# A preparation stage in another order, key maxima sent in one transfer, and the first low key parts on GpSimd

**Profiler page.** One profiled execution on the slowest core, in us unless ns is written; L12 is line 12 of the kernel. 1 busy time (PEld: TensorE's weight loads), 2 busy tenths in 40 slices (PEclk: granted clock), 3 DMA queues, 4 the chain that ended last, 5 costly groups with the idle time before them and its releaser, 6 DMA issues. The chain is left out here.

```text
span 480.6 us, 7779 instructions; the slowest of 8 cores (473.2 to 480.6 us)
## 1 busy us (share of the span) xinstructions
PE 405.2 (84%) x2541; PEld 289.6 (60%) x2541; DVE 335.7 (70%) x797; ACT 219.3 (46%) x463; POOL 251.6 (52%) x223
## 2 busy tenths in 40 slices
PE   1758596969995999999999989998998677887795
PEld 1536274747765767767667767676775334764485
DVE  7585989796869669855858957447002499769974
ACT  2552401341262325454333553353543378877964
POOL 7326000594336817849917959867897645114110
PEclk9997999997997999999999999999999789999999
DMA  7690694000055171046270064090471020001100
GB/s 200 133 204 5 142 208 109 1 0 2 2 120 110 31 159 41 1 99 133 56 162 16 2 131 101 15 206 12 97 232 24 1 57 0 1 2 33 25 0 18
DMA packets 23480, 34.76 MB, mean 72 GB/s; under 512 B 9820, under 2 KB 16486, under 8 KB 21776
## 3 DMA queue, kind: packets, MB, share of 16 engines
q1 hardware_dynamic: 22240, 33.67, 32.3%
q10 hardware_dynamic: 1200, 0.59, 0.5%
HBM read 10.64 MB, written 0.20 MB: 23 GB/s over the span
## 5 line engine op out<-in xcount | busy, mean ns | idle before, releaser
L850 POOL TENSOR_TENSOR psum<-psum,prs 128x712 f32<-128x712 f32 (+2 forms) x96 | 148.4, 1561 | 17.9 <-ACT prs L770 13.8
L770 ACT ACTIVATE prs<-ps 128x712 f32<-128x712 f32 (+2 forms) x128 | 89.1, 697 | 135.7 <-PE ps L624 121.6
L918 DVE TENSOR_REDUCE whole<-ps 128x1 f32<-128x768 f32 (+2 forms) x84 | 80.2, 955 | 34.5 <-PE ps L603 33.3
L847 POOL TENSOR_TENSOR psum<-prs 128x712 f32<-128x712 f32 x16 | 27.7, 1749 | 97.8 <-ACT prs L770 49.6
L622 PE MATMUL ps<-qp,kH 128*128 128x356 f32 (+1 forms) x128 | 46.9, 367 | 7.0 <-issue 2.8
L640 PE MATMUL ps<-prs,cN 128*32 128x356 f32 (+2 forms) x256 | 45.9, 443 | 1.8 <-POOL prs L836 1.7
L640 PE MATMUL ps<-prs,V 128*32 128x356 f32 (+2 forms) x256 | 45.9, 443 | 0.0
L623 PE MATMUL ps<-qp,kp 128*128 128x356 f32 (+1 forms) x128 | 41.1, 321 | 0.0
L624 PE MATMUL ps<-qp,kH 128*128 128x356 f32 (+1 forms) x128 | 41.1, 321 | 0.0
L622 PE MATMUL ps<-qp,kp 128*128 128x356 f32 (+1 forms) x128 | 41.1, 321 | 0.0
L623 PE MATMUL ps<-qp,kL 128*128 128x356 f32 (+1 forms) x128 | 41.1, 321 | 0.0
(11 more groups left out here) (276 smaller groups left out, 942.1 us busy)
## 6 DMA issues: line engine op xcount, KB each, us to landing
kp<-ks SPq DMA_DIRECT2D x48, 256.0 KB, 5.0
qp<-qs SPq DMA_DIRECT2D x32, 192.0 KB, 3.1
qp<-qs SPq DMA_DIRECT2D x32, 96.0 KB, 3.0
wqkv<-in_w_qkv SPq DMA_DIRECT2D x1, 1536.0 KB
f_vO<-f_vN SPq DMA_DIRECT2D x10, 128.0 KB, 2.3
cs<-in_cos_slots SPq DMA_DIRECT2D x4, 256.0 KB, 6.4
wk<-in_w_wink SPq DMA_DIRECT2D x1, 768.0 KB, 9.8
wselk<-in_w_selk SPq DMA_DIRECT2D x1, 768.0 KB, 9.7
```

Source lines behind the costliest of these rows:

```text
L770: act.activation(prs[:, n % NPR, :, lo:], pair(k)[:, :, lo:NQ], ACT.Exp).then_inc(free[k], 1)
L847: pool.tensor_tensor(psum[b][:, e, :, lo:], prs[:, nth(u, 0, e) % NPR, :, lo:], tile[:, :, lo:], ALU.add).then_inc(S(f"summed{e}"), 1)
L850: pool.tensor_tensor(psum[b][:, e, :, lo:], psum[b][:, e, :, lo:], tile[:, :, lo:], ALU.add).then_inc(S(f"summed{e}"), 1)
L918: dve.tensor_reduce(whole[:, n:n + 1], scores[:, 0:2 * w - P], AX.X, ALU.max).then_inc(S("open_keys"), 1)
```

**Starting point.**

| what | value |
|---|---|
| time, median of 3 (lowest to highest) | 483.21 us (482.76 to 484.09) |
| profiled execution: own time / span of its slowest core | 482.39 us / 480.6 us |
| spans of the 8 cores | 473.2 to 480.6 us, clock 0.957 to 0.967 |
| TensorE busy | 405.2 us, 84% |
| VectorE / ScalarE / GpSimd busy | 335.7 (70%) / 219.3 (46%) / 251.6 us (52%) |
| first product of the scores (S of the first pair) | 81.42 us |
| first step of the later layers on the chain of waits | 374.41 us |

**Computes.**

```python
nq = _rms(x @ w_cq, g_qnorm)
q = concat([nq @ w_dq_nope, rope(nq @ w_dq_rope)])       # 16 heads of 32 + 64
gate = softmax((x @ w_gate).mean(axis=1))
ckv = _rms(x @ w_ckv, g_kvnorm)                          # key and value latents
k1 = concat([ckv @ w_dk_nope, rope(x @ w_krope) / 16])
kw = rope_part(x @ w_wink); vw = x @ w_winv
a1 = attn(q, k1, ckv @ w_dv, causal=True)
a2 = attn(q, ks, vs)                                     # 32 selected tokens
a3 = attn(q, kw, vw, causal=True)
out = (g[0] * a1 + g[1] * a2 + g[2] * a3) @ w_proj
```

**Change tried.**

- SyncE: w_lat, w_winv and w_wink get semaphores of their own; the second half of x moves from ScalarE's queue to the middle of SyncE's; most weights (late_weights) are no longer waited for in preparation but where attention reads them.
- VectorE: the copies z and zq of the latents go; squares, rotations and scalings read PSUM; cN moves from GpSimd to VectorE; statistics and normalisation of the second half of x come last.
- TensorE: the latent products come before the weight transposes; two chains of values, odd and even, with their own semaphores.
- GpSimd: the clears of qp[0], kp[0] move from preparation to attention, where all four are now cleared; it makes the low key parts of quad 0 (kl of u = 0).
- Maxima: a tile of 24 rows, high part and a zero low part, is sent in one transfer in place of four of 3 rows.

```diff
-def prepare(nc, ins, K, late, ps, S):
+def prepare(nc, ins, K, late, ps, S, A):
-    EARLY = 6
+    EARLY = 4
...
         weights = [
-            *[(wq[0:QL, g, n, :]..., ins["w_q"]...) for g in range(QUADS) for n in range(3)],
-            *[(K["cs"][HALF * r:HALF * (r + 1)], ins["cos_slots"][0:HALF]) for r in range(4)],
+            *[(K["cs"][HALF * r:HALF * (r + 1)], ins["cos_slots"][0:HALF]) for r in range(4)], *query_weights(0),
             (K["res"][:], ins["x_own"].rearrange("(t p) c -> p t c", p=P)),
+        ]
+        later_weights = [
             (late["wproj4"][:], w_proj.rearrange("(g p) c -> p g c", p=P)),
-
+            *query_weights(1), *query_weights(2), *query_weights(3),
...
+            sp.dma_start(wlat[:], ins["w_lat"]).then_inc(S("wlat_loaded"), 16)
             for dst, src in small:
                 sp.dma_start(dst, src).then_inc(S("small_loaded"), 16)
-            for dst, src in first:
-                sp.dma_start(dst, src).then_inc(S("first_loaded"), 16)
+            sp.dma_start(wwinv[:], ins["w_winv"]).then_inc(S("wwinv_loaded"), 16)
+            sp.dma_start(wk[:], ins["w_wink"].rearrange("c h d -> c (h d)")).then_inc(S("wk_loaded"), 16)
+            for c in range(2, 4):
+                sp.dma_start(x[:, chunk(c), :], x_v[:, chunk(c), :]).then_inc(S(f"x_loaded{c}"), 16)
             for dst, src in weights:
                 sp.dma_start(dst, src).then_inc(S("weights_loaded"), 16)
+            for dst, src in later_weights:
+                sp.dma_start(dst, src).then_inc(A("late_weights"), 16)
             sp.wait_ge(S("weights_loaded"), WEIGHTS)
...
-            for g in range(KT // 2):
-                dve.wait_ge(S("lat_full"), g + 1)
-                dve.tensor_copy(z[:, 2 * g:2 * g + 2, :], ...).then_inc(S("lat_copied"), 1)
-            for j in range(QT):
-                t = KT - QT + j
-                dve.tensor_copy(zq[:, j, :], ...).then_inc(S("latq_copied"), 1)
...
+            dve.tensor_tensor(K["cN"][:], latents(QL, QL + KVL), rrms[:, 0:KT].unsqueeze(2).to_broadcast([P, KT, KVL]), ALU.mult).then_inc(S("cN"), 1)
+            diagonal(0, wdk_diag)
+            diagonal(1, late["diag"])
+            for c in range(2, 4):
+                statistics(c)
             for c in range(2):
                 ... kL1 ...
+            values_out(5)
+            for c in range(2, 4):
+                normalise(c)
+            values_out(7)
...
-            for n, tile in enumerate((K["qp"][0], K["kp"][0])):
-                pool.memset(tile[QK:].bitcast(F32), 0.0).then_inc(S("rows_cleared"), 1)
-                pool.wait_ge(S("rows_cleared"), n + 1)
-            pool.memset(K["qp"][0][QK:QK + 2]...[:, :, 0, :].bitcast(F32), 1.0).then_inc(S("query_rows"), 1)
...
-                    for e in range(2):
-                        for a in range(2):
-                            n = QT * (2 * e + a)
-                            if u == 1:
-                                sp.wait_ge(S("rows_set"), 1)
-                            sp.dma_start(qp[b][QK:QK + 1, e, a, HI, :].bitcast(F32).rearrange("x (j p) -> x j p", p=P),
-                                         mT[n:n + QT, :].bitcast(F32)).then_inc(S(f"maxrows{b}"), 16)
+                    if u < 2:
+                        sp.wait_ge(S("rows_set"), u + 1)
+                    rows = qp[b][QK:QK + 1].rearrange("x e a s q -> x (e a s q)").bitcast(F32)
+                    sp.dma_start(rows.rearrange("x (n p) -> x n p", p=P), mT[:].bitcast(F32)).then_inc(S(f"maxrows{b}"), 16)
...
-            for tile in (kp[1], qp[1]):
+            for n, tile in enumerate(kp + qp):
                 pool.memset(tile[QK:].bitcast(F32), 0.0).then_inc(S("rows_cleared"), 1)
-                pool.wait_ge(S("rows_cleared"), 1 if tile is kp[1] else 2)
-            pool.memset(qp[1][QK:QK + 2, :, :, HI, :]..., 1.0).then_inc(S("rows_set"), 1)
+                pool.wait_ge(S("rows_cleared"), n + 1)
+            for n, tile in enumerate(qp):
+                pool.memset(tile[QK:QK + 2, :, :, HI, :]..., 1.0).then_inc(S("rows_set"), 1)
...
+                if op == "kl" and u == 0:
+                    for n, s in enumerate((X2, X1)):
+                        pool.wait_ge(S("k_hi"), n + 1)
+                        pool.tensor_tensor(KS[s][:, LO, :], KS[s][:, LO, :].bitcast(F32), KS[s][:, HI, :].bitcast(F32), ALU.subtract).then_inc(S("k_lo"), 1)
```

More of the change, by code:

```diff
@@ L101, in prepare @@
         causal = sb("causal", [P, 2 * P])
-        z = sb("z", [P, KT, LAT])
-        zq = sb("zq", [P, QT, QL])
         zqn = sb("zqn", [P, QT, QL])
@@ L120, in prepare, with query_weights @@
         w_proj = ins["w_proj"]
-        small = [(wlat[:], ins["w_lat"]), (cosn[:], ins["cos_keys"]), (cols[:], ins["cols"]), (kx1[QK:, :], ins["key_rows"]),
+        small = [(cosn[:], ins["cos_keys"]), (cols[:], ins["cols"]), (kx1[QK:, :], ins["key_rows"]),
                  (causal[:], ins["causal"]), (wqn[:], ins["w_dq_nope"]), (wdk[:], ins["w_dk_nope"]), (wdv[:], ins["w_dv"])]
-        first = [(wwinv[:], ins["w_winv"]), (wk[:], ins["w_wink"].rearrange("c h d -> c (h d)"))]
+        def query_weights(g):
+            return [(wq[0:QL, g, n, :].rearrange("l (r d) -> l r d", d=HALF), ins["w_q"][:, 4 * g:4 * g + 4, HALF * n:HALF * (n + 1)]) for n in range(3)]
         weights = [
-            *[(wq[0:QL, g, n, :].rearrange("l (r d) -> l r d", d=HALF), ins["w_q"][:, 4 * g:4 * g + 4, HALF * n:HALF * (n + 1)]) for g in range(QUADS) for n in range(3)],
-            *[(K["cs"][HALF * r:HALF * (r + 1)], ins["cos_slots"][0:HALF]) for r in range(4)],
+            *[(K["cs"][HALF * r:HALF * (r + 1)], ins["cos_slots"][0:HALF]) for r in range(4)], *query_weights(0),
             (K["res"][:], ins["x_own"].rearrange("(t p) c -> p t c", p=P)),
+        ]
+        later_weights = [
             (late["wproj4"][:], w_proj.rearrange("(g p) c -> p g c", p=P)),
+            *query_weights(1), *query_weights(2), *query_weights(3),
             *[(wp[64 * e + VD:64 * e + 2 * VD, :, :], w_proj.rearrange("(p e d) c -> e d p c", e=2, d=VD)[e]) for e in range(2)],
@@ L148, in _, with latents @@
                 sp.dma_start(x[:, chunk(c), :], x_v[:, chunk(c), :]).then_inc(S(f"x_loaded{c}"), 16)
+            sp.dma_start(wlat[:], ins["w_lat"]).then_inc(S("wlat_loaded"), 16)
             for dst, src in small:
                 sp.dma_start(dst, src).then_inc(S("small_loaded"), 16)
-            for dst, src in first:
-                sp.dma_start(dst, src).then_inc(S("first_loaded"), 16)
+            sp.dma_start(wwinv[:], ins["w_winv"]).then_inc(S("wwinv_loaded"), 16)
+            sp.dma_start(wk[:], ins["w_wink"].rearrange("c h d -> c (h d)")).then_inc(S("wk_loaded"), 16)
+            for c in range(2, 4):
+                sp.dma_start(x[:, chunk(c), :], x_v[:, chunk(c), :]).then_inc(S(f"x_loaded{c}"), 16)
             for dst, src in weights:
                 sp.dma_start(dst, src).then_inc(S("weights_loaded"), 16)
+            for dst, src in later_weights:
+                sp.dma_start(dst, src).then_inc(A("late_weights"), 16)
             sp.wait_ge(S("weights_loaded"), WEIGHTS)
+        def latents(lo, hi, part=slice(2, 6)):
+            return ps[:, part, :].rearrange("p k (e n) -> p (k e) n", e=2)[:, :, lo:hi]
         @block.vector
@@ L171, in normalise, with diagonal, values_out @@
                 for t in range(CH * c, CH * (c + 1)):
-                    dst = y[:, t, :] if t < KT else late["yn"][:, t - KT, :]
-                    dve.tensor_scalar(dst, x[:, t, :], mv[:, t, 0:1], rstd[:, t:t + 1], ALU.subtract, ALU.mult).then_inc(S("y_ready"), 1)
+                    dve.tensor_scalar(y[:, t, :] if t < KT else late["yn"][:, t - KT, :], x[:, t, :], mv[:, t, 0:1], rstd[:, t:t + 1], ALU.subtract, ALU.mult).then_inc(S("y_ready"), 1)
+            def diagonal(n, dst):
+                dve.wait_ge(S("weightsT"), 1)
+                dve.wait_ge(S("diag_zero"), 2)
+                for r in range(4):
+                    rows = slice(32 * r, 32 * r + 32)
+                    dve.tensor_copy(dst[rows, :, rows], ps[rows, 6, P * n:P * (n + 1)].rearrange("p (g d) -> p g d", g=QUADS)).then_inc(S("diag"), 1)
+            def values_out(t):
+                dve.wait_ge(S("odd_values"), t // 2 + 1)
+                dve.tensor_copy(V[:, t, :], ps[:, 7, :]).then_inc(S("odd_kept"), 1)
             for name in ("kL1", "kH1"):
@@ L182, in _ @@
                 normalise(c)
-            for c in range(2, 4):
-                statistics(c)
             dve.wait_ge(S("small_loaded"), SMALL)
@@ L189, in _ @@
             dve.tensor_copy(K["identr"][:], ident[:]).then_inc(S("masks"), 1)
-            for g in range(KT // 2):
-                dve.wait_ge(S("lat_full"), g + 1)
-                dve.tensor_copy(z[:, 2 * g:2 * g + 2, :], ps[:, 2 + g, :].rearrange("p (e n) -> p e n", e=2)[:, :, QL:QL + LAT]).then_inc(S("lat_copied"), 1)
-            for j in range(QT):
-                t = KT - QT + j
```

(132 more changed lines are left out.)

**Effect.** The edit saved 2.9% of the run time.

| | time, median | ratio to before, 95% interval |
|---|---|---|
| before | 482.99 us (4 runs) | |
| after | 469.19 us (4 runs) | 0.971 (0.966 to 0.977) |

The kernel is 13.8 us faster, where 5.2 us were forecast. The profiled execution after took 466.77 us; its cores span 461.3 to 465.0 us at clocks of 0.959 to 0.970.

A forecast was written before the change was run, and what follows sets the result against it. The front was taken as bound by the late last load, later attention by a nearly always busy TensorE. Preparation 5, key parts -1, single transfer +1.2 gave 5.2 us: 483.2 - 5.2 = 478.0 us, range 475.2 to 481.0.

The forecast's parts named there:

- Later TensorE is nearly always busy and nothing there is touched: After the start of attention: TensorE stays busy, so a gain at the front reaches the end almost whole; no gain of its own.
- VectorE should set the end ... about 5 us gained: Preparation: VectorE, not the last load, sets the end near 31.5 us; attention starts near 32 us, about 5 us gained.
- the collision with the memset: Start of preparation: a small VectorE group took 2.71 us beside a GpSimd memset of 3.51; removal worth some 1.5 us.
- I count 1 us lost: Attention, first quad: low key parts perhaps 2.5 us slower on GpSimd, mostly hidden by SyncE's key transfers; 1 us lost.
- One transfer gives back about 1.2 us: Before the first scores: issuing the maxima's four transfers took 2.85 us; one gives back about 1.2 us, nothing in steady part.
- The rival, the clears of GpSimd blocking VectorE's query work: Early attention: blocks up to 3 us at two or three places, key parts add 3; about 485 us; slower given 0.05.

**Why the prediction was wrong.**

The direction was right; the time, 469.2 us, fell outside 475.2 to 481.0.

**"Later TensorE is nearly always busy and nothing there is touched": the step that failed.** The main cause of the gain is there, and it had no term in the forecast: an address. The tile of the maxima grew, and with it the tiles laid out behind it moved by 32 bytes, among them prs, the input of GpSimd's additions. The kernel before with nothing but an unused tile of 32 bytes in that place took 0.986 of its time (0.979 to 0.994), 6.6 us less, close to half of the 13.8. The largest piece of that is one VectorE scaling of the output weights, which took 6.6 us on all eight cores before and 1.5 us after; while it was held up TensorE stood still for 5.2 us and then ran at the lower clock (0.50 granted from 153 to 157 us). With that scaling moved to ScalarE in the kernel before, the stretch between the denominators of the first two pairs took 35.2 us instead of 40.7, and the kernel 0.992 of its time, some 4 us less. The Trainium skill (SBUF — State Buffer, "SBUF: two separate sides") says that VectorE, in some of its operations, and GpSimd share a pair of ports as an exclusive lock: whichever starts first holds it for its whole instruction. The traces agree that VectorE is blocked, but there it waited not only for the addition of 1.7 us that was running but for the whole rest of the chain, four additions in all, and with the tiles 32 or 64 bytes further on it got in at the first boundary. What in the address does this was not found, nor which of the moved tiles: the additions were 0.03 us shorter at the two good places (1.72 against 1.75 us), and the scaling came up to 0.1 us nearer to their end, but one core had the short scaling with the long additions. That the place of the tiles decides is shown; the mechanism is open.

**"VectorE should set the end ... about 5 us gained" from preparation.** The mechanism held: the last load no longer holds the block, the collision with the memset is gone (2.71 to 0.17 us), and VectorE ends at 28.2 us, earlier than the 31.5 us foreseen. The size was off: the 36.94 us at which attention started before was that of one late core, and the eight had a median of 34.6; after it is 30.7, so 3.9 us. With preparation alone changed the kernel took 478.8 us, 0.6% or some 3 us less than before.

**"I count 1 us lost" for the key parts on GpSimd.** Not refuted. They took 4.67 us there against about 2.4 on VectorE, near the 2.5 us of difference for which the forecast had no row, and the key transfers started 1.0 us later in the median core for it, the first scores 0.7. With this move undone the kernel after took 468.2 us, and 469.3 with it, measured beside it and with nothing changed but the tiles another 32 bytes on: a difference of the right sign, within the noise.

**"One transfer gives back about 1.2 us", nothing in the steady part.** Mis-sized: the single transfer is worth 4.2 us (473.4 us with four, 469.3 with one; 472.4 to 474.9 against 467.7 to 470.1 over the executions). In the median core the first scores come 0.8 us later with four, the first denominators 1.9 us and the last 2.6; the rest was not located. TensorE's wait ahead of the first scores is 2.8 us in the median core before and 0.2 after, where it is still 1.5 us on two cores. A clock dip followed it on some cores: in the kernel before three of eight ran at 0.59 to 0.68 in the 4 us after the wait, and with four transfers put back into the kernel after three at 0.65 to 0.69, while in the kernel after all eight stood at 1.00. The steady part does gain in one place: from the denominators of pair 3 to those of pair 4 the median core takes 39.8 to 40.0 us in every profiled kernel with four transfers and 39.2 to 39.3 in all with one.

**The rival, the clears of GpSimd blocking VectorE's query work:** it did not come about; a subtraction of two SBUF tiles beside them kept its 0.95 us.

The sum that the runs give: 3 us of preparation, 6.6 of the address, 4.2 of the single transfer, and nothing that can be told from the noise for the key parts, together 13.8 us. That it comes out so exactly is luck, as the address alone is known only to between 2.8 and 10.4 us. Where the forecast missed 8.6 us, 6.6 are the address, 3 the transfer that was valued too low and 1 the loss that was counted for the key parts and does not show in the time, less 2 for a preparation valued too high.

**What to carry to other kernels.**

When a tile changes its size, everything allocated behind it moves, and here 32 bytes were worth 6.6 us: before crediting a gain to the code, move the tiles alone with an unused one. Look for VectorE instructions between SBUF tiles that take several times their usual duration beside a GpSimd chain, and move them to ScalarE or to where GpSimd is idle. And read where a stage starts from the median of the cores, not from the slowest.

**What the runs showed of the hardware that was not expected.**

- Moving GpSimd's input and four tiles beside it by 32 bytes took a kernel to 0.986 of its time (0.979 to 0.994); the 1024-wide scaling beside GpSimd's additions went from 6.6 to 1.5 us, the additions from 1.75 to 1.72.
- VectorE can be held over every boundary of a GpSimd chain: the scaling of 6.60 us came during one addition, lost three boundaries between additions and ended half a microsecond after the last.
- Two cores of one execution had scalings of 1.62 and 6.61 us with the same program, 1.07 and 1.10 us ahead of the end of the running addition.
